# Twelve-block decoder, fp32: top-k scores lowered in PSUM by ScalarE and an identity product, maxima paced, experts written out

### Which function is being tuned?

```python
# L3 cross-attention (core): 4 heads of 32, 6404 keys
scores = jnp.einsum('bthd,bghd->bhtg', Q, K) / np.sqrt(DH)
topv, topi = jax.lax.top_k(scores, K_TOP)                  # K_TOP = 32
probs = jax.nn.softmax(topv, axis=-1)
attn = jnp.zeros_like(scores).at[bi, hi, ti, topi].set(probs)
c_t = jnp.einsum('btg,bgd->btd', attn.mean(axis=1), V)
# L0 experts: 16 + 1 shared, 256 wide; each expert takes its 128 best tokens
scores = jax.nn.softmax(logits, axis=-1).transpose(0, 2, 1)
topk_w, topk_idx = jax.lax.top_k(scores, cap)
h = jax.nn.gelu(g, approximate=False) * u                  # g, u = x_tok @ Wg, x_tok @ Wu
eo = jnp.einsum('becf,edf->becd', h, Wd) * topk_w[..., None]
# L1 experts: 8, top 2, gelu * gate, as above.   L3 experts: 8, 128 wide, all of them:
h = jax.nn.relu(jnp.einsum('bsd,edh->bseh', x, W1) + b1)
y = jnp.einsum('bseh,eho->bseo', h, W2) + b2
out = jnp.einsum('bse,bseo->bso', gate, y)
```

### What does the change do?

In the top-k stage the second passes inside the loop no longer use VectorE. ScalarE reads the scores' bank and writes `below = relu(-1e25 * score)` in bf16; TensorE adds `-identity x below` to the same bank; ScalarE then takes the exponential, and `values` reads that. VectorE's multiplication is left only in the last second pass. `paced` replaces `together`: the 13 first-pass steps of a token tile fall in 10 of every 13 second-pass tiles. The lag of `values` is 3 tiles in place of 2.

The experts are written out, without the loop and without GpSimd's copy: matmuls read `w_all` directly, the weights come by one DMA per expert with semaphores for lots of four, and the outputs of a half come two units behind its hidden units. In L0 the shared expert comes first, and 7 units (8 on TensorE) are put inside the router's 16 turns.

```diff
 def expert_sum(...):
-    uses = 2 * FC
+    uses, LAG = 2 * FC, 2
+    order = [(first + i) % E for i in range(E)]
+    lots = [(0, 1)] + [(a, min(a + 4, E)) for a in range(1, E, 4)]
 # sync
-                eng.dma_start(w_all[:, :, :], weights).then_inc(loaded, 16)
+                for i, (a, b) in enumerate(lots):
+                    for e in sorted(order[a:b]):
+                        eng.dma_start(w_all[:, e, :], weights[:, e, :]).then_inc(loaded[i], 16)
 # gpsimd
-                with eng.Fori(0, E) as e:
-                    eng.wait_ge(used, e + 1)
-                    eng.tensor_copy(w_s[:, :], w_all[:, e, :]).then_inc(staged, 1)
...
 # tensor
+                def steps():
+                    for v in range(n_units):
+                        unit(v)
+                        for e, hf in outputs_due(v):
+                            output(e, hf)
+                        yield
+                aside = steps()
+                r["tensor"](eng, aside, early + 1)
+                for _ in aside:
+                    pass
...
-                    eng.wait_ge(y_done, 8 * e + 8)
-                    eng.sem_inc(used, 1)
 # l0_ffn, vector
-            for _ in range(cap // 8):
+            for turn in range(cap // 8):
+                if turn % 2 == 0 and turn // 2 <= n_aside and turn > 0:
+                    next(aside)
                 chain.did(eng.max(m8[:, :], wT[:, :]))
...
 def l3_top_by_threshold(...):
-    n_b, LAG, NB = len(tiles), 2, 3
+    n_b, LAG, NB = len(tiles), 3, 3
+    STEEP = 1e25
+    def paced(first, second):
+        done = 0
+        for k in range(n_second):
+            next(second)
+            q, r = divmod(k + 1, len(slots))
+            turns = len(slots) * q + min(len(slots), -(-r * len(slots) // 10))
+            target = n_first if k == n_second - 1 else min(turns, len(steps))
+            while done < target:
+                next(first)
+                done += 1
 # tensor, second pass
+                    def push(k):
+                        eng.wait_ge(below_ready, h * n_b + k + 1)
+                        eng.matmul(ring_b[:, k % NB, :], minus_ident[:, :], below[:, k % NB, :],
+                                   start=False, stop=True, skip_group_check=True).then_inc(pushed, 1)
...
                     for k in range(n_second):
                         if k < n_b:
                             scores(k)
+                        if 1 <= k <= n_b and not by_vector:
+                            push(k - 1)
                         if k >= LAG:
                             values(k - LAG)
 # scalar, second pass
+                                eng.activation(below[:, k % NB, :], ring_b[:, k % NB, :], ACT.Relu,
+                                               scale=-STEEP).then_inc(below_ready, 1)
+                        if 1 <= k <= n_b and not by_vector:
+                            eng.wait_ge(pushed, h * n_b + k)
+                            exponentials(k - 1)
 # vector, second pass
-                        if k < n_b:
-                            eng.wait_ge(e_ready, h * n_b + k + 1)
+                        if k < n_b and by_vector:
+                            eng.wait_ge(e_ready, h * n_b + k + 1 + NB)
                             pr = PR[:, k % NB, :]
                             eng.scalar_tensor_tensor(pr, ring_b[:, k % NB, :], 0.0, pr, ALU.is_ge,
                                                      ALU.mult).then_inc(p_ready, 1)
```

More of the change, by code:

```diff
@@ L2409, in l2_attn, with expert_sum @@
         token_attention(env, "l2a", d ** -0.5, tok, t["l2a_wo4"], causal=False)
-def expert_sum(env, tag, E, F, glu, router, weights, biases=None, route_n=0):
+def expert_sum(env, tag, E, F, glu, router, weights, biases=None, first=0, early=0):
     nc = env.nc
@@ L2420, in expert_sum, with outputs_due @@
     cols = (2 if glu else 1) * F + FC * D
-    uses = 2 * FC
+    uses, LAG = 2 * FC, 2
+    order = [(first + i) % E for i in range(E)]
+    n_units = E * uses
+    lots = [(0, 1)] + [(a, min(a + 4, E)) for a in range(1, E, 4)]
+    lot_of = lambda e: next(i for i, (a, b) in enumerate(lots) if a <= e < b)
+    def outputs_due(v):
+        for e in range(E):
+            for hf in range(2):
+                at = e * uses + (hf + 1) * FC - 1 + LAG
+                if at == v or (v == n_units - 1 and at > v):
+                    yield e, hf
     with Phase(env, tag) as ph:
         w_all = ph.sb("w_all", [P, E, cols])
-        w_s = ph.sb("w_s", [P, cols])
         hid = ph.sb("hid", [P, 2, FC, BANK])
@@ L2430, in expert_sum @@
         n = norm_buffers(ph, misc)
-        loaded, staged, used = ph.sem("loaded"), ph.sem("staged"), ph.sem("used")
+        loaded, b_loaded = [ph.sem(f"loaded{i}") for i in range(len(lots))], ph.sem("b_loaded")
         gu_full, act_ready, hid_ready = ph.sem("gu_full"), ph.sem("act_ready"), ph.sem("hid_ready")
@@ L2436, in expert_sum @@
             b1_all = ph.sb("b1_all", [P, E])
-            b1_s = ph.sb("b1_s", [P, 1])
-        r = router(ph, misc, w_ready, loaded)
-        n_load = 1 + (biases is not None)
+        r = router(ph, misc, w_ready, b_loaded)
         with nc.Block() as block:
@@ L2445, in _ @@
                 if biases is not None:
-                    eng.dma_start(b1_all[:, :], biases).then_inc(loaded, 16)
-                eng.dma_start(w_all[:, :, :], weights).then_inc(loaded, 16)
+                    eng.dma_start(b1_all[:, :], biases).then_inc(b_loaded, 16)
+                for i, (a, b) in enumerate(lots):
+                    for e in sorted(order[a:b]):
+                        eng.dma_start(w_all[:, e, :], weights[:, e, :]).then_inc(loaded[i], 16)
             @block.gpsimd
@@ L2450, in _ @@
             def _(eng):
-                eng.sem_inc(used, 1)
                 r["gpsimd"](eng)
-                eng.wait_ge(loaded, 16 * n_load)
-                with eng.Fori(0, E) as e:
-                    eng.wait_ge(used, e + 1)
-                    eng.tensor_copy(w_s[:, :], w_all[:, e, :]).then_inc(staged, 1)
-                    if biases is not None:
-                        eng.tensor_copy(b1_s[:, :], b1_all[:, bass.ds(e, 1)]).then_inc(staged, 1)
             @block.tensor
             def _(eng):
-                r["tensor"](eng)
@@ L2463, in _ @@
[L2463 to L2466, removed]
-                        for c in range(FC):
[L2468 to L2483, removed]
-                    eng.wait_ge(y_done, 8 * e + 8)
-                    eng.sem_inc(used, 1)
@@ new lines, in unit @@
+                def unit(v):
+                    e, u = divmod(v, uses)
+                    hf, c = divmod(u, FC)
+                    a, b = lots[lot_of(e)]
+                    if u == 0:
+                        eng.wait_ge(loaded[lot_of(e)], 16 * (b - a))
+                    if v >= 2:
+                        eng.wait_ge(hid_ready, v - 1)
+                    for k in range(2 if glu else 1):
+                        o = k * F + c * P
+                        mm = eng.matmul(gu[:, v % 2, k, :], w_all[:, order[e], o:o + P],
+                                        env.XT[:, hf * BANK:(hf + 1) * BANK], start=True, stop=True)
+                    mm.then_inc(gu_full, 1)
@@ new lines, in output @@
+                def output(e, hf):
+                    eng.wait_ge(hid_ready, e * uses + (hf + 1) * FC)
+                    if e > 0:
+                        eng.wait_ge(y_done, 8 * (e - 1) + 4 * hf + 4)
+                    for q in range(4):
+                        for c in range(FC):
+                            o = cols - FC * D + c * D
+                            mm = eng.matmul(yo[:, hf, q * P:(q + 1) * P], hid[:, hf, c, q * P:(q + 1) * P],
+                                            w_all[:, order[e], o:o + D], start=(c == 0), stop=(c == FC - 1))
+                    mm.then_inc(y_full, 1)
@@ L2490, in _ @@
                 r["scalar"](eng)
[L2491 to L2502, removed]
+                if biases is not None:
+                    eng.wait_ge(b_loaded, 16)
+                for v in range(n_units):
+                    e, u = divmod(v, uses)
+                    hf, c = divmod(u, FC)
+                    eng.wait_ge(gu_full, v + 1)
+                    if glu:
+                        if v >= 2:
+                            eng.wait_ge(hid_ready, v - 1)
+                        eng.activation(act[:, v % 2, :], gu[:, v % 2, 0, :], ACT.Gelu).then_inc(act_ready, 1)
+                    else:
+                        if e > 0:
+                            eng.wait_ge(y_full, 2 * (e - 1) + hf + 1)
+                        eng.activation(hid[:, hf, c, :], gu[:, v % 2, 0, :], ACT.Relu,
+                                       bias=b1_all[:, order[e]:order[e] + 1]).then_inc(hid_ready, 1)
                 norm_scalar(ph, eng, n)
@@ L2507, in _, with add @@
                 chain = Chain(eng, vec)
-                r["vector"](eng, chain)
-                eng.wait_ge(w_ready, 1)
[L2510 to L2523, removed]
+                def add(e, hf):
```

(89 more changed lines are left out.)

### What does the profiler show before the change?

How to read it: one execution, slowest core, us unless ns; L and a number is a source line. 1 busy time by engine, 2 the same in 40 slices (tenths; PEclk the granted TensorE clock), 3 DMA queues, 4 the chain that set the end, 5 groups by cost and what they waited for, 6 DMA issues and landing times. The chain is left out here.

```text
span 8256.9 us, 110776 instructions
## 1 busy us (share of the span) xinstructions
PE 7085.1 (86%) x38895; PEld 3121.9 (38%) x38895; DVE 5368.8 (65%) x8319; ACT 3438.1 (42%) x5970; POOL 3058.7 (37%) x2426
## 2 busy tenths in 40 slices
PE   7998899999678799999697999999999956676855
PEld 6786222222243343443322434443344321222344
DVE  4554888888434466666474666666666667888744
ACT  2332577777322244444253444444444421222421
POOL 1110000000000188888102888888888932000000
PEclk9998899999797899999898999999999977788956
DMA  1000000000000111010001110111011000000000
GB/s 34 2 2 9 10 9 8 7 9 4 33 1 10 28 30 43 14 42 1 20 7 28 30 43 17 41 30 43 27 30 38 5 11 3 1 0 0 0 4 12
DMA packets 64501, 141.19 MB, mean 17 GB/s; under 512 B 18265, under 2 KB 33057, under 8 KB 59394
## 3 DMA queue, kind: packets, MB, share of 16 engines
q1 hardware_dynamic: 63586, 134.00, 6.3%
q10 hardware_dynamic: 384, 0.39, 0.0%
HBM read 77.88 MB, written 33.95 MB: 14 GB/s over the span
## 5 line engine op out<-in xcount | busy, mean ns | idle before, releaser
L1043 POOL TENSOR_TENSOR l2x_acc<-l2x_acc,l2x_PR 128x512 f32<-128x512 f32 (+1 forms) x1430 | 1840.1, 1320 | 248.5 <-ACT l2x_PR L1282 243.7
L1282 ACT ACTIVATE l2x_PR<-l2x_ring_b 128x512 f32<-128x512 f32 x1632 | 910.6, 598 | 1040.9 <-PE l2x_ring_b L1155 1032.8
L1369 DVE TENSOR_REDUCE l2x_mx<-l2x_ring_a 128x1 f32<-128x1024 f32 x768 | 907.1, 1219 | 352.6 <-PE l2x_ring_a L1112 337.4
L1747 ACT ACTIVATE l0xs_PR<-l0xs_ring_b 128x512 f32<-128x512 f32 x1632 | 886.2, 596 | 436.5 <-PE l0xs_ring_b L1656 430.9
L1779 DVE TENSOR_REDUCE l0xs_mx<-l0xs_ring_a 128x1 f32<-128x1024 f32 x768 | 906.3, 1220 | 237.1 <-PE l0xs_ring_a L1627 231.2
L1043 POOL TENSOR_TENSOR l1x_acc<-l1x_acc,l1x_PR 128x512 f32<-128x512 f32 x710 | 914.4, 1322 | 120.6 <-ACT l1x_PR L1282 118.4
L1166 PE MATMUL l2x_oacc<-l2x_PR,l2x_V 128*64 128x512 f32 x3264 | 780.8, 603 | 0.0
L1282 ACT ACTIVATE l1x_PR<-l1x_ring_b 128x512 f32<-128x512 f32 x816 | 453.6, 598 | 542.8 <-PE l1x_ring_b L1155 538.8
L1155 PE MATMUL l2x_ring_b<-l2x_qb,l2x_kb_ones 66*128 66x512 f16 x1632 | 622.0, 381 | 0.0
L1154 PE MATMUL l2x_ring_b<-l2x_qa,l2x_ka 128*128 128x512 f16 x1632 | 621.0, 381 | 0.4 <-ACT l2x_PR L1282 0.4
L2456 POOL COPY l0f_w_s<-l0f_w_all 128x768 f32 x17 | 14.0, 822 | 1634.3 <-DMA l0f_w_all<-in_l0f_w 1391.9
(11 more groups left out here) (809 smaller groups left out, 11686.8 us busy)
## 6 DMA issues: line engine op xcount, KB each, us to landing
l2x_ka<-l2x_k_parts SPq DMA_DIRECT2D x28, 816.0 KB
l2x_k_parts<-l2x_stage SPq DMA_DIRECT2D x84, 256.0 KB
l2x_kb_ones<-l2x_k_parts SPq DMA_DIRECT2D x14, 816.0 KB
l1x_ka<-l1x_k_parts SPq DMA_DIRECT2D x12, 816.0 KB
l1x_k_parts<-l1x_stage SPq DMA_DIRECT2D x36, 256.0 KB
l0f_w_all<-in_l0f_w SPq DMA_DIRECT2D x1, 6528.0 KB, 18.3
l1x_kb_ones<-l1x_k_parts SPq DMA_DIRECT2D x6, 816.0 KB
l1x_ka<-l1x_stage SPq DMA_DIRECT2D x24, 128.0 KB
```

The source lines that it names most:

```text
L1043: eng.tensor_tensor(to, to, pr, ALU.add).then_inc(summed, 1)
L1282: eng.activation(PR[:, k % NP_, :], ring_b[:, k % RB, :], ACT.Exp, scale=scale).then_inc(e_ready, 1)
L1369: eng.tensor_reduce(m[:, tt, c:c + 1], slot[:, :], AX.X, ALU.max).then_inc(a_free, 1)
L1747: eng.activation(PR[:, k % NP_, :], ring_b[:, k % RB, :], ACT.Exp, scale=scale).then_inc(e_ready, 1)
```

### How fast was the old version?

| what | value |
|---|---|
| time, median of 3 runs | 8261.68 us |
| the profiled execution: its own time, its span | 8258.71 us, 8256.9 us |
| granted TensorE clock, mean, share of full | 0.911 |
| busy in the span | PE 86%, DVE 65%, ACT 42%, POOL 37% |
| top-k stage, first pass of head 0 (6915 to 7068 us) | PE 63.03, DVE 137.63 us busy, clock 0.51 |
| top-k stage, last second pass (7722 to 7845 us) | PE 115.64, DVE 79.56, ACT 60.68 us busy, clock 1.00 |
| one `best_of_tile` on VectorE | from 7384.33 to 7391.06 us |
| L0 router, 16 turns of maxima and replacement | 2180.5 to 2221.4 us |
| L1 experts' loop (3967 to 4080 us, 8 experts) | PE 91.19, DVE 44.02 us busy, clock 0.95 |

### What was expected?

TensorE was to replace VectorE as the top-k loop's limit; gains of 132 (loop) + 54 + 14 (L0) + 26 (L1) + 20 (L3) = 246 us gave 8015 us, range 7970 to 8080.

### What happened to the run time?

Slower: a run takes 32.8% more time than it did.

The changed kernel takes 10990.92 us (median of 4 runs, 10967.07 to 10999.89) against 8265.9 us for the kernel before on the same chip: the ratio is 1.3284, with a 95% interval of 1.3245 to 1.3322. It is 2725 us slower, where 246 us less was forecast. The profiled execution took 10967.07 us, with a span of 10965.3 us.

A forecast was written before the change was run, and what follows sets the result against it.

The forecast's parts named there:

- in sum 246 us: Whole kernel: 132 us from the top-k loop, 54 and 14 in L0, 26 in L1, 20 in L3.
- two experts put into the router: L0: two experts' work moved into the router gives 14 us more, less the work VectorE then does there.
- table reloads: Top-k loop, ScalarE: each relu/exponential switch reloads its table, 2.6 us more per tile over 306 tiles, near 8700 us; chance 3%.
- The top-k loop's term: Top-k loop in L3: a turn takes about 173 us in place of 217, 132 us less over three turns.
- 151 + 12 + 8: Top-k turn: 1.48 us x 102 = 151 of TensorE work, about 12 serial end, 8 x 1 us meeting after sortings.
- The serial end: End of each top-k loop turn, where work runs in series: about 12 us.
- The experts' terms: Experts written out: L0 54 us plus 14 for the router, L1 26 us, L3 20 us less.
- The last second pass: Top-k stage, second pass behind the loop: stays as it was, no gain.

### Why was the prediction wrong?

The main cause of the outcome is a branch that the data decides. The top-k stage tests each row's threshold, and if any row fails, the block is done again by a fallback, which takes the best of all 6404 scores of each row and costs 2887 us here (3241.5 us between the stage's end and L3's experts against 354.3 us before). The change puts L0's shared expert first in the sum into the stream; this changes only the rounding, and with this data it flips the test. With that order put back in the changed kernel (and so no expert's work inside the router), it took 8120.9 us and the fallback did not run. With nothing but that order changed in the old kernel, it took 11191.5 us and the fallback ran. With the order kept but the threshold no longer compared with the 32nd and 33rd score, it took 8103.5 us: the failing test is one of these two comparisons. That the two scores nearly tie is read from the code and not measured.

**The failed step.** The prediction ended in "in sum 246 us", a sum over the stages shown in the profile before. It took for granted that the same stages run after the change. It summed the reordering ("two experts put into the router") as a move of work, worth 14 us, and never asked whether the sum's order could reach a decision further on. In the profile before, the untaken side leaves no row. What it does show is the reading of the flag, and the code shows the rest, in `fell_short`, which the changed function writes:

```profile
L4018 DVEq TENSOR_LOAD <-l3x_fell_short x1: 323/323/323, 7848.1 to 7848.1; - x1
```

Slower was given 4%, of which 3% were for table reloads and none for this branch, so that chance was no foresight.

**The strongest way to be slower.** The prediction named table reloads between relu and exponential, with 3%, and 8700 us. (Its sum does not come out: 306 x 2.6 us is 796 us, which less the gain of 246 us gives 550 us over the kernel before, near 8810 us.) None happened: from 6981 to 7559 us, nearly the whole of the three loop turns, ScalarE shows only these groups, and no table load:

```profile
L3495 ACT ACTIVATE l3s_below<-l3s_ring_b 128x512 bf16<-128x512 f32 x303 | 180.9, 597 | 215.9 <-PE l3s_ring_b L3401 215.9
L3486 ACT ACTIVATE l3s_PR<-l3s_ring_b 128x512 f32<-128x512 f32 x305 | 180.6, 592 | 0.6 <-PE l3s_ring_b L3407 0.6
L3479 ACT ACTIVATE l3s_best<-l3s_best 128x256 f32<-128x256 f32 x2 | 0.8, 416 | 25.2 <-DVEq L3563 25.2
```

The Trainium skill, page "ScalarE: Activation LUTs", section "Table sets: the hidden batching unit", says that cheap functions such as relu are in every table set. The trace agrees: 303 relus among 305 exponentials of the tiles caused no load.

**The top-k loop's term: 132 us forecast, 65 us measured.** The direction was right: VectorE's 68.9 us of multiplications went from each turn, ScalarE's busy time rose to 111 us a turn, and TensorE became the limit, busy for 168 of 198 us. The length was not: a turn was put at 173 us (its terms, 151 + 12 + 8, make 171) and takes 592.8 / 3 = 198 (219 before). The second turn, 24.6 us over 173, shows where. Behind each sorting of a token tile's best scores on VectorE, TensorE was allowed 1 us, eight times. It waited seven times, for 2.06 to 2.42 us and 15.2 us in all, which is 7 us more. The slower clock had no term: in the next 3.7 us it was 0.54 to 0.63 behind five of these seven, so that a pair of fp32 products took 1.57 us in place of 1.02. Restarts with that slow stretch between them lay 23.40 us apart, without it 21.71 us, so it cost an estimated 5 x 1.7 = 8.5 us. In the old order of sums, pacing the first pass so that the first second-pass tile behind a sorting holds one first-pass step in place of two shortened this wait to 1.45 to 1.83 us; the clock was 1.00 behind all of them, and it took 11 us off every turn (591.0 to 557.2 us over three). About 9 us are left for the turn's end and start. The serial end was put at 12 us. The timeline has TensorE without new scores of the second pass from 7353.0 us until 7371.5 us: the last sorting (7354.3 to 7361.0) stands with nothing but the last products with V beside it, behind it come the copies of the sums, the threshold and its tests, and then one more wait of 3.04 us:

```profile
7352.98 0.38 PE L3401 MATMUL l3s_ring_b<-l3s_qa,l3s_ka 128*128 x1
...
7354.48 2.74 PE L3418 MATMUL l3s_oacc<-l3s_PR,l3s_V 128*128 128x512 f32 x6
...
7361.04 1.29 DVE L3591 COPY l3s_OT<-l3s_oacc 128x512 f32<-128x512 f32 x2
7361.87 0.63 PE L3426 MATMUL l3s_y_ps<-ident,l3s_OT 128*128 128x128 f32 x4 [4.65 <-DVE l3s_OT L3591]
...
7371.52 0.60 PE L3401 MATMUL l3s_ring_b<-l3s_qa,l3s_ka 128*128 x1 [3.54 <-DVE l3s_qa L3576]
...
7376.87 0.60 PE L3378 MATMUL l3s_ring_a<-l3s_ka,l3s_qa 128*128 x1 [3.04 <-DVE l3s_cand L3544]
```

That end alone was not tried in a run of its own.

**The experts' terms held.** Forecast were 68 us in L0 (54 for the loop written out, 14 for the router), 26 in L1 and 20 in L3; measured 65.2, 21.9 and 21.4. In L0 the work put inside the router gave 10 of them. Between 2236 and 2390 us of the changed kernel TensorE is never idle:

```profile
2236.00:2390.00 154.00, 154.00 (x700) 96.97 (x699) 72.52 (x174) 35.07 (x59) 0.00 (x0) 0.99 0.00 1
```

**The last second pass** was to stay as it was and is 4 us shorter. So without the branch the change is worth 178 us of the forecast 246 by the trace, and 2.2% (ratio 0.9784, interval 0.9739 to 0.9828) in the run with the blunted tests, where 3.0% was forecast; nearly all that is missing is in the loop's term.

### What carries over to other kernels?

Before summing stages, look for branches that data decides, above all a fallback behind a numerical test: its work leaves no row in a profile where it is not taken, and any change ahead of it that alters rounding (the order of a sum, a fused step) can take it. Give it a price and a chance of its own, and put work into idle time only in an order that keeps the sums as they were, or make the test stand a near tie (untried here). Here the work that needed the new order was worth 10 us, and the fallback that it set off cost 2887 us. Where one engine waits for another in bursts, forecast the wait and the slower clock that can follow it together.

### What did the runs show of the hardware?

In the top-k loop of the changed kernel TensorE waited 2.06 to 2.44 us behind each of 21 sortings of a token tile's best scores on VectorE (seven a turn), and the granted clock over the next 3.7 us of uninterrupted work was 0.54 to 0.63 behind 16 of them and 1.00 behind 5. The same wait of 2.07 us came before both 0.59 and 1.00, so the length of the wait alone did not decide it. With another pacing of the first pass the waits were 1.45 to 1.83 us, and the clock was 1.00 behind all 21. In the stretch with the fallback TensorE was busy for 1741 of 3241 us, and the mean granted clock over 7681 to 10922 us was 0.64:

```profile
7681.00:10922.00 3241.00, 1740.58 (x9215) 1279.74 (x9215) 2201.36 (x1254) 685.13 (x818) 4.83 (x14) 0.64 0.00 1
```
